# Gated cross-attention with a top-2 expert layer on eight cores: maxima and query projections one step sooner, batch 1's small work later in the expert stage

## The chip, the cores and the metric

The kernel runs on the 8 cores of one Trainium2 chip. Each core takes two of the 16 batches and works alone: no core waits for another. The metric is the device time in microseconds of the slowest core. The kernel before has a median of 382.15 us over 3 runs (381.48 to 382.68).

## The reference, cut to what matters

For each batch there are 256 tokens of 128 numbers and a context of 1601 rows of 128 numbers.

```python
xn = layer_norm(layernorm(x)); cn = layer_norm(context)
q = (xn @ Wq) in 16 heads of 64;  k, v = halves of cn @ Wkv     # one key and value head for all 16
out = softmax(q @ k.T / 8) @ v  -> (256, 1024) @ Wo
out = out + (silu(gate) * h) @ Wff2                             # h, gate = halves of xn @ Wff1
x = x + tanh(g_xattn) * out
z = layernorm(x); probs = softmax(z @ router_w.T); the two best of 8, divided by their sum -> cw
y = sum over e of cw[:, e] * (gelu(z @ w1[e]) @ w2[e])          # w1[e]: 128x512, w2[e]: 512x128
x = x + tanh(g_ffn) * y
```

All 8 experts are computed for all tokens; cw is zero for those not chosen.

## The kernel before, in words

**Attention.** The work of a core is cut into 8 rounds (4 for each batch). A round has 4 heads of 256 tokens, which are 1024 columns of queries, and goes through 13 steps, one for each tile of 128 keys. There are 104 steps, numbered s = 13 r + kt (k0 to k12 below). In a step the two halves of 512 columns go through the same stations. TensorE makes the scores (L1381 with K and the rounded queries QH, L1382 with the rests QL), two steps ahead of the rest (`ahead(s + LAG, ...)`). ScalarE makes the exponentials, once rounded to 16 bits (PH, L573 and L579) and once in 32 bits (L575 and L585). VectorE subtracts the two for the first half (`low_probabilities`, L1023) and GpSimd for the second (L769), which gives PL, and TensorE multiplies PH and PL by the values (`weigh`, L1404 to L1408, 24 small matmuls). From step 91 on VectorE does GpSimd's part too (L1029). TensorE's second scores of a step wait until VectorE has read the bank that they go to, with the previous step's `low_probabilities`.

**The shift of a round.** The exponentials need an upper bound of each query group's scores. It comes from 32 maxima for each round (`("max", r, m)`): TensorE computes a block of scores of 128 queries with 400 keys (L1286), and VectorE takes its maximum over the keys (L979). After a round's 32nd maximum VectorE reduces them further and transposes the result (`group_shift`, L809, L811, L818), and four small DMAs of the SyncE queue (`shift_rows`, L414) put it in a row of QL. The first scores of round r wait for these DMAs.

**The queries of a round.** The job `("q", r)` is a projection of four matmuls (L1183). ScalarE rounds the result (L480) and VectorE takes the rest (L803), two instructions each, and then a DMA of SyncE copies the rounded half (`dup_queries`, L408). The first maximum of the round waits for this DMA.

**The order of the small work.** `_place_jobs` writes down by hand at which step each small job is issued on TensorE: projections of queries and keys, transposes (t, otr, v), the output projection (wo), and the transposes of the router (zt, lt, ltr, cwt, pick). `plan` then puts the maxima of each round in a window of 13 steps that ends at step k`MAX_END` of the round before, 1 to 4 a step, where its table of loads has room. SyncE goes through the same list. A job's result is in one of three banks in turn, which must be read before the bank is used again. ScalarE and VectorE read most jobs one step after TensorE has issued them. Maxima are read in the same step by VectorE.

**Beside this.** `beside(s)` on VectorE normalises the second context in steps 0 to 6 (`norm_context`) and batch 0's tokens for the router in steps 83 to 87 (`norm_tokens`, the lines L908 to L932). In step 7 GpSimd goes on with the second context's moments (`second_moments`, L697 to L719). It waits there for VectorE's first guess of the root, made at the end of step 6 (L897, L900), and its own step 7 of L769 stands behind this wait. The weights of the experts come by two DMAs of GpSimd's queue from 44 us on.

**The expert stage.** It has 16 units q: unit q is expert q mod 8 of batch q div 8. `expert_in` (L1429) is two halves of six matmuls, ScalarE makes the gelus (rounded, and in full, L593 to L604), VectorE takes the rests (`low_hidden` L1034, `low_second` L1039), `expert_out` (L1447) is 12 matmuls, and VectorE weights and adds (`weighted`, L1063, L1067). The small work of batch 1 (its zt, lt, ltr, cwt and pick) stands in between by an order written out by hand, once for each engine. Unit 8 is the first that needs batch 1's tokens, and `weighted(8)` the first that needs its pick.

Of the kernel before, what the change touches and what calls it, by code (L numbers as in the profile page):

```python
# [54 lines left out]
NQ = B * E  # L55
# [11 lines left out]
ALONE = NS - KT  # L67
SPLIT_AT = 3 * KT
LIFT = 22.0
MAX_END = 8  # L70
PRE = KT - 1 - MAX_END
EARLY = 10
VSPLIT = [(0, 7), (7, KT)]
# [18 lines left out]
def _place_jobs():  # L92
    def at(r, kt, *job):
        FIXED.setdefault(r * KT + kt, []).append(job)

    for r in range(R):
        if r + 1 < R:
            at(r + 1, 2, "otr", r)
        if r + 2 < R:
            at(r, 6, "q", r + 2)  # L100
    for m in range(NK):
        at(1, (1, 4, 8, 11)[m], "t", m)
        at(2, (0, 1, 3, 4)[m], "kv", m)
    for u in range(2):
        at(3, (5, 8)[u], "v", u)

    at(0, 3, "ff2", 0)
    at(0, 7, "ff2", 1)
    at(4, 4, "wo", 0, 0)
    at(4, 7, "wo", 0, 1)  # L110
    at(6, 3, "str", 0)
    at(6, 12, "zt", 0)
    at(7, 1, "lt", 0)
    at(7, 2, "ltr", 0)
    at(7, 10, "cwt", 0)
    at(7, 11, "pick", 0, 0)
    at(7, 12, "pick", 0, 1)

    at(R - 1, 7, "wo", 1, 0)
    FIXED[NS] = [("otr", R - 1), ("wo", 1, 1), ("str", 1), ("pick", 0, 2), ("pick", 0, 3), ("zt", 1), ("lt", 1),  # L120
                 ("ltr", 1), ("cwt", 1), ("pick", 1, 0), ("pick", 1, 1), ("outt", 0), ("pick", 1, 2), ("pick", 1, 3),
                 ("outt", 1)]
# [17 lines left out]
def plan():  # L140
# [8 lines left out]
    for r in range(1, R):  # L149
        window = range(max(0, (r - 1) * KT - PRE), (r - 1) * KT + MAX_END + 1)  # L150
        count = dict.fromkeys(window, 0)
# [28 lines left out]
def build(nc, x, ctx_in, ln, gates_in, Wq, Wkv, Wo, Wff1, Wff2, router_wT, w1, w2, out):  # L180
    stack = ExitStack()
    with stack:
# [202 lines left out]
        with nc.Block() as block:  # L385
# [62 lines left out]
            def _(act):  # L448
# [139 lines left out]
                def gelus(q, half):  # L588
                    if half == 0:
                        act.wait_ge(h_mm, 2 * q + 1)  # L590
                        if q >= 2:
                            act.wait_ge(y_mm, q - 1)
                        nc.scalar.activation(hid_hi[:, q % 2, 0, :], half_bank(NS + q, 0), ACT.Gelu).then_inc(gelu_done, 1)  # L593
                        if q >= 2:
                            act.wait_ge(h_lo_first, q - 1)
                        nc.scalar.activation(P32[:, q % 2, 0:CH], half_bank(NS + q, 0), ACT.Gelu).then_inc(gelu_done, 1)  # L596
                    else:
                        act.wait_ge(h_mm, 2 * q + 2)
                        nc.scalar.activation(hid_hi[:, q % 2, 1, :], half_bank(NS + q, 1), ACT.Gelu).then_inc(gelu_done, 1)
                        if q >= 2:  # L600
                            act.wait_ge(h_lo_second, q - 1)
                        else:
                            act.wait_ge(lo_rest, NS - 1 + q)
                        nc.scalar.activation(P32[:, q % 2, CH:GC], half_bank(NS + q, 1), ACT.Gelu).then_inc(gelu_done, 1)  # L604
# [16 lines left out]
                def evacuate_late(*job):  # L621
                    evacuate(job, AT[job][1])
# [7 lines left out]
                gelus(4, 0)  # L630
                evacuate_late("pick", 0, 3)
                gelus(4, 1)
                evacuate_late("zt", 1)
                gelus(5, 0)
                gelus(5, 1)
                evacuate_late("lt", 1)
                gelus(6, 0)
                gelus(6, 1)
                gelus(7, 0)
                gelus(7, 1)  # L640
                evacuate_late("ltr", 1)
                gelus(8, 0)
                gelus(8, 1)
                evacuate_late("cwt", 1)
                gelus(9, 0)
                evacuate_late("pick", 1, 0)
                gelus(9, 1)
                evacuate_late("pick", 1, 1)
                gelus(10, 0)
                evacuate_late("pick", 1, 2)  # L650
                gelus(10, 1)
                evacuate_late("pick", 1, 3)
                for q in range(11, NQ):
                    gelus(q, 0)
                    gelus(q, 1)

# [127 lines left out]
            def _(dve):  # L784
# [247 lines left out]
                def low_hidden(q):  # L1032
                    dve.wait_ge(gelu_done, 4 * q + 2)
                    dve.tensor_tensor(hid_lo[:, q % 2, 0, :], P32[:, q % 2, 0:CH], hid_hi[:, q % 2, 0, :],  # L1034
                                      ALU.subtract).then_inc(h_lo_first, 1)

                def low_second(q):
                    dve.wait_ge(gelu_done, 4 * q + 4)
                    dve.tensor_tensor(hid_lo[:, q % 2, 1, :], P32[:, q % 2, CH:GC], hid_hi[:, q % 2, 1, :],  # L1039
                                      ALU.subtract).then_inc(h_lo_second, 1)  # L1040
# [83 lines left out]
                def evacuate_late(*job):  # L1124
                    evacuate(job, AT[job][1])
# [13 lines left out]
                for part in (2, 3, 4):  # L1139
                    norm_tokens(1, part)  # L1140
                weighted(2)
                evacuate_late("zt", 1)
                low_hidden(4)
                low_second(4)
                low_hidden(5)
                weighted(3)
                low_second(5)
                evacuate_late("ltr", 1)
                low_hidden(6)
                weighted(4)  # L1150
                low_second(6)
                low_hidden(7)
                weighted(5)
                low_second(7)
# [24 lines left out]
            def _(pe):  # L1179
# [233 lines left out]
                def expert_in(q, u):  # L1413
                    e, b = expert_of(q)
                    if b == 0 and u == 0:
                        pe.wait_ge(w_split, 2 * e + 2)
                    if e == 0 and u == 0:
                        here = AT[("zt", b)][1]
                        pe.wait_ge(job_bank(here)[1], here // JRING + 1)

                    if 2 * q + u >= SRING:
                        pe.wait_ge(gelu_done, 2 * (2 * q + u - SRING + 1))
                    else:
                        await_bank_read(2 * (NS + q) + u - SRING)
                    for k in (2 * u, 2 * u + 1):
                        bank = half_bank(NS + q, u)[:, k % 2 * N:(k % 2 + 1) * N]
                        ws = slice(k * P, (k + 1) * P)
                        for j, (w, z) in enumerate(((w1_hi, z_hi), (w1_hi, z_lo), (w1_lo, z_hi))):
                            mm = pe.matmul(bank, w[:, e, ws], z[:, tokens_of(b)], start=(j == 0), stop=(j == 2))  # L1429
                    mm.then_inc(h_mm, 1)  # L1430

                def expert_out(q):
                    e, b = expert_of(q)
                    if q >= 2:
                        pe.wait_ge(y_used, q - 1)
                    else:
                        pe.wait_ge(o_evac, 2 * R)
                    for k in range(NB):
                        half, cols = k // 2, slice(k % 2 * N, (k % 2 + 1) * N)
                        if k == 0:  # L1440
                            pe.wait_ge(h_lo_first, q + 1)
                        elif k == 2:
                            pe.wait_ge(h_lo_second, q + 1)
                        hi, lo = (h[:, q % 2, half, cols] for h in (hid_hi, hid_lo))
                        ws = slice(k * P, (k + 1) * P)
                        for j, (w, h) in enumerate(((w2_hi, hi), (w2_hi, lo), (w2_lo, hi))):
                            mm = pe.matmul(expert_output(q), w[:, e, ws], h,  # L1447
                                           start=(k == 0 and j == 0), stop=(k == NB - 1 and j == 2))
                    mm.then_inc(y_mm, 1)
# [39 lines left out]
                def side_late(*job):  # L1489
                    side(job, AT[job][1])  # L1490
# [15 lines left out]
                expert_out(3)  # L1506
                expert_in(5, 0)
                expert_in(5, 1)
                side_late("zt", 1)
                expert_out(4)  # L1510
                expert_in(6, 0)
                side_late("lt", 1)
                side_late("ltr", 1)
                expert_in(6, 1)
                expert_out(5)
                for q in range(6, NQ):
                    if q == 9:
                        side_late("pick", 1, 0)
                        side_late("pick", 1, 1)
                        side_late("outt", 0)  # L1520
                    if q == 10:
                        side_late("pick", 1, 2)
                        side_late("pick", 1, 3)
                    if q + 1 < NQ:
                        expert_in(q + 1, 0)
                        expert_in(q + 1, 1)
                    if q == 8:
                        side_late("cwt", 1)
                    expert_out(q)
                side_late("outt", 1)  # L1530


# [23 lines left out]
```

## Time and profile before

| what | value |
|---|---|
| median of 3 runs | 382.15 us |
| the profiled execution, its own time | 384.74 us |
| its span on the slowest core (core 7) | 383.0 us |
| spans of the cores | 376.0 to 383.0 us |
| PE, busy share of the span | 90% |
| DVE (VectorE) | 77% |
| ACT (ScalarE) | 78% |
| POOL (GpSimd) | 44% |
| maxima on VectorE (L979), mean of one | 569 ns |

How it is read: the views below are of core 7, in microseconds from the start of its span. PE is TensorE, PEld its weight load, SPq the SyncE queue. The slowest core alone sets the time. Round 0 starts at 43 us, round 7 at 290 us and the expert stage at 318 us.

### The profile page before, as it was taken

What the parts mean: (1) busy time and instruction counts of PE and PEld (TensorE: products, weight loads), DVE (VectorE), ACT (ScalarE), POOL (GpSimd) and SP (SyncE); (2) the same over time, 40 slices, a digit from 0 to 9 for tenths busy, and PEclk for the clock granted to TensorE, in tenths of its full rate; (3) what the DMA queues carried; (4) which work ended last, traced back from release to release, by engine and by line L of the source; (5) the groups of instructions that cost most, each with busy time, mean ns of one, the idle gap of its engine ahead of it and who ended that gap; (6) DMA issues with size and microseconds to landing.
All of it is one profiled execution on the core that took longest, in us unless ns stands there. A gap on an engine that the chain in (4) does not pass through costs nothing.

```text
span 383.0 us, 9566 instructions; the slowest of 8 cores (376.0 to 383.0 us)
## 1 busy us (share of the span) xinstructions
PE 344.6 (90%) x3802; PEld 277.4 (72%) x3802; DVE 296.3 (77%) x650; ACT 298.0 (78%) x574; POOL 170.4 (44%) x199
## 2 busy tenths in 40 slices
PE   0589796988999999999999999999979999979995
PEld 0455475776887768788788778878756778969894
DVE  3769795748888879888987798899894766677675
ACT  1475755748999999899987789988868989668782
POOL 3116623466766534487676577777742000000000
PEclk9999989889999999999999999999998999999999
DMA  6433095010001003000100100010000000000000
GB/s 174 139 72 113 11 268 163 3 27 3 2 2 30 2 2 74 2 3 3 30 3 0 29 2 3 10 22 2 2 2 3 3 2 2 0 3 0 15 2 15
DMA packets 6584, 11.85 MB, mean 31 GB/s; under 512 B 1290, under 2 KB 4108, under 8 KB 6540
## 3 DMA queue, kind: packets, MB, share of 16 engines
q1 hardware_dynamic: 5196, 6.98, 7.2%
q0 software_dynamic: 1056, 4.19, 4.1%
q8 instruction: 30, 0.49, 0.6%
q10 hardware_dynamic: 288, 0.07, 0.1%
q14 instruction: 14, 0.11, 0.1%
HBM read 8.00 MB, written 0.26 MB: 22 GB/s over the span
## 4 chain that ended last, share of the span: by engine, by line
PE 65%; DVE 12%; ACT 7%; issue 5%; DMA 4%; SPq 3%; DVEq 2%; POOL 1%; POOLq 1%; ACTq 0%
PE PS L1381 11%; PE PS L1382 9%; PE PS L1286 9%; PE PS L1429 5%; PE PS L1447 5%; PE PS L1404 5%; PE PS L1408 4%; PE PS L1406 4%; SPq L414 3%; DVE cm L979 2%; DMA QL<-mxT 2%; PE PS L1240 2%; PE PS L1318 2%; DMA ctx_sb<-ctx_dram 2%; DVE PL L1023 2%
## 5 line engine op out<-in xcount | busy, mean ns | idle before, releaser
L979 DVE TENSOR_REDUCE cm<-PS 128x1 f32<-128x400 f32 x224 | 121.1, 569 | 34.0 <-PE PS L1286 32.3
L769 POOL TENSOR_TENSOR PL<-P,PH 128x512 f16<-128x512 f32 (+1 forms) x91 | 105.6, 1160 | 83.2 <-ACT P L585 78.6
L1381 PE MATMUL PS<-QH,K 128*128 128x512 f32 (+1 forms) x208 | 97.6, 469 | 6.4 <-DVE PL L1023 3.8
L1404 PEld LDWEIGHTS PS<-VH,PH 128*128 128x128 f16 (+1 forms) x832 | 75.8, 98 | 26.9 <-issue 15.8
L1404 PE MATMUL PS<-VH,PH 128*128 128x65 f16 (+1 forms) x832 | 89.6, 197 | 5.8 <-POOL PL L769 5.0
L1406 PE MATMUL PS<-VL,PH 128*128 128x64 f16 (+1 forms) x832 | 88.6, 194 | 0.0
L1408 PE MATMUL PS<-VH,PL 128*128 128x65 f16 (+1 forms) x832 | 88.3, 195 | 0.0
L579 ACT ACTIVATE PH<-PS 128x512 f16<-128x512 f32 (+1 forms) x104 | 62.0, 597 | 31.4 <-PE PS L1382 30.3
L1382 PE MATMUL PS<-QL,K 128*128 128x512 f32 (+1 forms) x208 | 83.4, 401 | 0.0
L1023 DVE TENSOR_TENSOR PL<-PS,PH 128x512 f16<-128x512 f32 (+1 forms) x104 | 70.8, 681 | 9.0 <-ACT PS L575 8.4
L1408 PEld LDWEIGHTS PS<-VH,PL 128*128 128x128 f16 (+1 forms) x832 | 77.5, 99 | 0.0
L1406 PEld LDWEIGHTS PS<-VL,PH 128*128 128x128 f16 (+1 forms) x832 | 77.5, 100 | 0.0
L1286 PE MATMUL PS<-K,QH 128*128 128x400 f32 x224 | 69.2, 359 | 2.5 <-DVE QL L803 0.8
L573 ACT ACTIVATE PH<-PS 128x512 f16<-128x512 f32 (+1 forms) x104 | 62.5, 601 | 7.9 <-PE PS L1382 7.6
L575 ACT ACTIVATE PS<-PS 128x512 f32<-128x512 f32 (+1 forms) x104 | 63.3, 609 | 0.0
L585 ACT ACTIVATE P<-PS 128x512 f32<-128x512 f32 (+1 forms) x104 | 61.6, 593 | 0.0
L1286 PEld LDWEIGHTS PS<-K,QH 128*128 128x128 f32 x224 | 42.5, 191 | 18.5 <-DVE cm L979 3.3
L1381 PEld LDWEIGHTS PS<-QH,K 128*128 128x128 f32 (+1 forms) x208 | 39.1, 188 | 15.1 <-DVE PL L1023 5.5
L1382 PEld LDWEIGHTS PS<-QL,K 128*128 128x128 f32 (+1 forms) x208 | 39.5, 190 | 3.3 <-issue 0.9
L760 POOL TENSOR_TENSOR w_lo<-w_raw,w_hi 128x256 fp32r<-128x256 f32 x32 | 23.5, 736 | 0.0
L1447 PE MATMUL PS<-QH,w_hi 128*128 128x256 f32 x64 | 18.8, 294 | 2.6 <-DVE QL L1034 2.1
L1429 PE MATMUL PS<-z_hi,w_hi 128*128 128x256 f32 x64 | 18.9, 296 | 0.4 <-ACT P L596 0.4
(198 smaller groups left out, 521.7 us busy)
## 6 DMA issues: line engine op xcount, KB each, us to landing
w_raw<-w_dram POOLq DMA_DIRECT2D x2, 2048.0 KB, 16.9
QH<-QH SPq DMA_DIRECT2D x8, 256.0 KB, 2.9
K<-K SPq DMA_DIRECT2D x2, 416.0 KB, 3.9
ctx_sb<-ctx_dram SPq DMA_DIRECT2D x3, 256.0 KB, 6.1
ctx_sb<-ctx_dram SPq DMA_DIRECT2D x1, 768.0 KB, 6.2
wq_sb<-Wq_dram SPq DMA_DIRECT2D x1, 512.0 KB, 7.0
w_raw<-Wff_dram SPq DMA_DIRECT2D x1, 512.0 KB, 8.8
wo_sb<-Wo_dram SPq DMA_DIRECT2D x1, 512.0 KB, 10.6
```

Source lines behind the costliest of these rows:

```text
L573: nc.scalar.activation(PH[0:kp, s % PRING, 0:CH], half_bank(s, 0)[0:kp, :], ACT.Exp, scale=SCALE).then_inc(exp_done, 1)
L575: nc.scalar.activation(half_bank(s, 0)[0:kp, :], half_bank(s, 0)[0:kp, :], ACT.Exp, scale=SCALE).then_inc(exp_done, 1)
L579: nc.scalar.activation(PH[0:kp, s % PRING, CH:GC], half_bank(s, 1)[0:kp, :], ACT.Exp, scale=SCALE).then_inc(exp_done, 1)
L769: nc.gpsimd.tensor_tensor(PL[0:kp, s % PRING, CH:GC], P32[0:kp, s % 2, CH:GC], PH[0:kp, s % PRING, CH:GC], ALU.subtract).then_inc(lo_rest, 1)
L979: dve.tensor_reduce(cm[:, m // MC, m % MC:m % MC + 1], bank[:, 0:MCHUNKS[m % MC][1]], AX.X, ALU.max).then_inc(free, 1)
L1023: dve.tensor_tensor(PL[0:kp, s % PRING, 0:CH], half_bank(s, 0)[0:kp, :], PH[0:kp, s % PRING, 0:CH], ALU.subtract).then_inc(lo_dve, 1)
L1286: mm = pe.matmul(bank[:, 0:w], QH[:, col:col + P], K1[r // G][:, c0:c0 + w], start=True, stop=True)
L1381: pe.matmul(bank, K1[b][:, ks], QH[:, c0:c0 + CH], start=True, stop=False)
L1382: pe.matmul(bank, K2[b][:, ks], QL[:, c0:c0 + CH], start=False, stop=True).then_inc(scores_done, 1)
L1404: pe.matmul(O[:, half, o0:o0 + DH + 1], hi, VH[0:kp, b, kt, :], start=(kt == 0 and k == 0), stop=False, skip_group_check=True)
L1406: pe.matmul(O[:, half, o0:o0 + DH], hi, VL[0:kp, b, kt, :], start=False, stop=False, skip_group_check=True)
L1408: mm = pe.matmul(O[:, half, o0:o0 + DH + 1], lo, VH[0:kp, b, kt, :], start=False, stop=(kt == KT - 1), skip_group_check=True)
```

## The change

The windows of all maxima and the projections of the queries move by one step. One transpose of the values (`("v", 0)`) moves by two. In the expert stage the orders of TensorE, ScalarE and VectorE are rewritten for batch 1's small work. No instruction is added or removed.

```diff
-MAX_END = 8
+MAX_END = 7
 PRE = KT - 1 - MAX_END
...
-            at(r, 6, "q", r + 2)
+            at(r, 5, "q", r + 2)
...
-        at(3, (5, 8)[u], "v", u)
+        at(3, (3, 8)[u], "v", u)
...                                    # ScalarE, expert stage
                 gelus(4, 1)
-                evacuate_late("zt", 1)
                 gelus(5, 0)
                 gelus(5, 1)
-                evacuate_late("lt", 1)
+                evacuate_late("zt", 1)
                 gelus(6, 0)
                 gelus(6, 1)
+                evacuate_late("lt", 1)
                 gelus(7, 0)
                 gelus(7, 1)
                 evacuate_late("ltr", 1)
                 gelus(8, 0)
                 gelus(8, 1)
+                gelus(9, 0)
+                gelus(9, 1)
                 evacuate_late("cwt", 1)
-                gelus(9, 0)
+                gelus(10, 0)
                 evacuate_late("pick", 1, 0)
...                                    # and so on: each pick one unit later
...                                    # VectorE, expert stage
                 weighted(2)
-                evacuate_late("zt", 1)
                 low_hidden(4)
                 low_second(4)
                 low_hidden(5)
                 weighted(3)
                 low_second(5)
-                evacuate_late("ltr", 1)
+                evacuate_late("zt", 1)
                 low_hidden(6)
                 weighted(4)
                 low_second(6)
+                evacuate_late("ltr", 1)
...                                    # TensorE, expert stage
                 expert_in(5, 1)
+                expert_out(4)
                 side_late("zt", 1)
-                expert_out(4)
                 expert_in(6, 0)
-                side_late("lt", 1)
-                side_late("ltr", 1)
                 expert_in(6, 1)
                 expert_out(5)
+                side_late("lt", 1)
                 for q in range(6, NQ):
+                    if q + 1 < NQ:
+                        expert_in(q + 1, 0)
+                        expert_in(q + 1, 1)
+                    if q == 6:
+                        side_late("ltr", 1)
                     if q == 9:
                         side_late("pick", 1, 0)
...
-                    if q + 1 < NQ:
-                        expert_in(q + 1, 0)
-                        expert_in(q + 1, 1)
+                    expert_out(q)
                     if q == 8:
                         side_late("cwt", 1)
-                    expert_out(q)
                 side_late("outt", 1)
```

What `plan` makes of it, in maxima a step (the q marks the step with the queries' projection):

| steps | before | after |
|---|---|---|
| 0 to 4 | 2 1 1 3 3 | 3 2 2 3 4 |
| 5 to 9 | 3 3q 3 3 2 | 3q 2 3 3 3 |
| 18 to 21 | 4 3q 1 3 | 3q 2 2 3 |
| 31 to 34 | 3 3q 2 2 | 3q 2 2 3 |
| 57 to 60 | 1 3q 3 1 | 3q 2 3 1 |
| 84 to 86 | 3 3 2 | 3 2 0 |
| round 0 in all | 29 | 33 |
| rounds 1 to 5 in all | 164 | 163 |
| round 6 in all | 21 | 18 |

## Rows read from the trace of the kernel before

**Rows 1.** The view of the cores: span, mean granted clock.
```profile
core 1: 378.6 us, clock 0.994
core 7: 383.0 us, clock 0.981
```
**Rows 2.** Busy time by stretch, core 7: us, then PE, PEld, DVE, ACT, POOL; clock.
```profile
64.00:91.00 27.00, 21.64 (x215) 17.49 (x215) 15.21 (x31) 15.29 (x30) 15.35 (x30) 0.87 0.05 12
277.00:291.00 14.00, 11.26 (x138) 8.45 (x137) 10.16 (x27) 9.00 (x18) 5.86 (x6) 0.88 0.01 1
```
**Rows 3.** The view of waits: who waited for whom, us, times, longest.
```profile
PEld PS L1381 <- DMA QL<-mxT: 3.6, 5, 1.0
PE PS L1381 <- DMA QL<-mxT: 1.2, 3, 0.5
```
**Rows 4.** Chain of waits at the start of round 1: start, us, what.
```profile
88.37 1.74 DMA QL<-mxT
90.15 0.50 PE PS L1381
```
**Rows 5.** TensorE's timeline: a round's start (step 26); then three steps' first scores.
```profile
123.03 0.51 PE L1381 MATMUL PS<-QH,K 128*128 128x512 f32 x1 [0.53 <-DMA QL<-mxT]
...
236.36 0.47 PE L1381 MATMUL PS<-QH,K 128*128 128x512 f32 x1
...
238.73 0.40 PE L1381 MATMUL PS<-QH,K 128*128 128x512 f32 x1
...
240.85 0.40 PE L1381 MATMUL PS<-QH,K 128*128 128x512 f32 x1
```
**Rows 6.** The page's part 6, DMA issues: KB each, us to landing.
```profile
QH<-QH SPq DMA_DIRECT2D x8, 256.0 KB, 2.9
```
**Rows 7.** SyncE's timeline: the queries of round 4.
```profile
150.16 0.51 SPq L408 DMA_DIRECT2D QH<-QH  x1
```
**Rows 8.** TensorE's timeline: the first maxima of round 4.
```profile
153.74 0.53 PE L1286 MATMUL PS<-K,QH 128*128 128x400 f32 x2
```
**Rows 9.** GpSimd's timeline, steps 4 and 7; idle before, and what ended it.
```profile
65.30 1.15 POOL L769 TENSOR_TENSOR PL<-P,PH 128x512 f16<-128x512 f32 x1 [3.37 <-issue]
...
74.94 0.21 POOL L713 TENSOR_TENSOR kwork<-kroot 128x13 f32<-128x13 f32 x1 [3.85 <-DVE kroot L900]
```
**Rows 10.** VectorE's timeline, steps 6 and 7.
```profile
74.69 0.17 DVE L900 TENSOR_SCALAR kroot<-kroot 128x13 int32<-128x13 int32 x1
...
75.95 1.38 DVE L803 TENSOR_TENSOR QL<-PS,QH 64x512 fp32r<-64x512 f32 x2
```
**Rows 11.** TensorE's timeline, step 87.
```profile
286.24 0.68 PE L1381 MATMUL PS<-QH,K 128*128 128x512 f32 x1 [1.99 <-DVE PL L1023]
```
**Rows 12.** VectorE's timeline, steps 85 and 86.
```profile
281.32 0.16 DVE L925 SCALAR_TENSOR_TENSOR zroot<-zvar,zroot 128x2 f32<-128x2 f32 x1
281.56 0.69 DVE L1023 TENSOR_TENSOR PL<-PS,PH 128x512 f16<-128x512 f32 x1
...
284.34 1.07 DVE L925 SCALAR_TENSOR_TENSOR zroot<-zvar,zroot 128x2 f32<-128x2 f32 x1
```
**Rows 13.** GpSimd's timeline, the same stretch.
```profile
281.39 1.15 POOL L769 TENSOR_TENSOR PL<-P,PH 128x512 f16<-128x512 f32 x1 [1.01 <-ACT P L585]
284.25 1.15 POOL L769 TENSOR_TENSOR PL<-P,PH 128x512 f16<-128x512 f32 x1 [1.70 <-ACT P L585]
```
**Rows 14.** TensorE's timeline, expert stage.
```profile
341.09 0.36 PE L1447 MATMUL PS<-QH,w_hi 128*128 128x256 f32 x1 [1.62 <-DVE QL L1034]
...
344.35 0.26 PE L1345 MATMUL PS<-ident,logT 8*128 8x8 f32 x2 [0.55 <-ACT logT L554]
...
355.43 0.36 PE L1447 MATMUL PS<-QH,w_hi 128*128 128x256 f32 x1 [0.51 <-DVE QL L1034]
```
**Rows 15.** VectorE's timeline, expert stage.
```profile
338.88 0.42 DVE L1067 TENSOR_TENSOR acc<-acc,cnT 128x256 f32<-128x256 f32 x1
339.92 0.42 DVE L1011 TENSOR_TENSOR z_lo<-PS,z_hi 128x256 fp32r<-128x256 f32 x1 [0.62 <-ACT z_hi L552]
```

More of the change, by code:

```diff
@@ L643, in _ @@
                 gelus(8, 1)
+                gelus(9, 0)
+                gelus(9, 1)
                 evacuate_late("cwt", 1)
-                gelus(9, 0)
+                gelus(10, 0)
                 evacuate_late("pick", 1, 0)
-                gelus(9, 1)
+                gelus(10, 1)
                 evacuate_late("pick", 1, 1)
-                gelus(10, 0)
+                gelus(11, 0)
                 evacuate_late("pick", 1, 2)
-                gelus(10, 1)
+                gelus(11, 1)
                 evacuate_late("pick", 1, 3)
-                for q in range(11, NQ):
+                for q in range(12, NQ):
                     gelus(q, 0)
```

## The prediction

> **What bounds the kernel now.** I read the view of the cores first. Core 7 ends 4.4 us after core 1, at a lower mean clock [rows 1]. The slow stretch is then found in the busy times by stretch: from 64 to 91 us TensorE is busy for 21.6 of 27 us at a granted clock of 0.87 (some of that time at the lower of its two levels, 1.2 GHz), and from 277 to 291 us for 11.3 of 14 us at 0.88 [rows 2]. Between these stretches TensorE is nearly always busy, so there only its own work and short waits count. The reader is to see in the other groups what ends each wait: a DMA with the shift at the start of a round [rows 3 to 5], GpSimd in round 0 [rows 9], VectorE in step 87 [rows 11], and VectorE again in the expert stage [rows 14]. No work is added or taken away, so the forecast is the sum of waits that go and waits that come.
>
> **Part 1: the shift comes a step sooner.** In rounds 1 to 6 the first scores wait for the four small DMAs. TensorE stands still before them 3 times, 1.2 us in all, and its weight load 5 times, 3.6 us in all [rows 3]. The last of these DMAs lands 1.74 us after its issue at 88.37, and the scores start at 90.15 [rows 4]; in round 2 the wait is 0.53 us [rows 5]. A step with two maxima takes 2.12 us (238.73 to 240.85) [rows 5]. Issued 2.1 us sooner, every shift lands ahead of need, for the longest wait is 1.0 us. The gain lies between 1.2 us (TensorE's own idle time) and 3.6 us (the loader's, part of which passes under running matmuls). I take 1.7.
>
> **Part 2: the queries' copy.** Its distance to the first maximum that needs it is three steps before and after, but those steps hold less. For round 4 the copy is issued at 150.16 [rows 7], takes 2.9 us [rows 6], and the first maximum starts at 153.74 [rows 8]: 0.7 us to spare. The three steps after hold the same seven maxima there, so it still fits; where a job leaves the three steps (rounds 3 and 5), the spare time falls further. I cost it at 0, hidden under steps of 2.1 us each. If the cover goes, each 0.1 us missing costs as much in each of five rounds: up to 1.5 us for 0.3 us.
>
> **Part 3: fewer collisions in rounds 1 to 5.** A step with three maxima took 2.37 us (236.36 to 238.73), one with two 2.12 us [rows 5], so a maximum is worth 0.25 us of a step. Rounds 1 to 5 hold one maximum fewer: -0.25. The rests of the queries take VectorE 1.38 us [rows 10], and they now stand in a step with two maxima in place of one with up to three, and no longer beside wo(0,1) or the values' transposes. Where this was late, up to one such 1.38 us goes; where the banks fill anew, as much comes. I take -0.6 for the whole part, between -1.6 and +1.1.
>
> **Part 4: round 0.** It gets four maxima more. Three fall in steps 0 to 2, where VectorE also takes the second context's statistics: up to 3 x 0.48 = 1.4 us (0.48 is the time from one maximum's start to the next, twice 0.48 for each x2 row). But in step 4 GpSimd stands for 3.37 us behind its own queue ("issue"), ahead of 65.30, with VectorE long done [rows 9]. On the core that sets the time this covers the 1.4. On a core without this wait it is paid, and such cores have some time to spare. The maxima of steps 4 and 9 cost 0.25 each. The real price is in steps 6 and 7. GpSimd's step 7 waits 3.85 us for the guess of the root, made by VectorE at 74.69 after step 6's maxima [rows 9, 10]. After the change the queries of round 2 are issued in step 5. So their rests, 1.38 us, go on VectorE inside step 6, ahead of the guess, with one maximum fewer (-0.48), and they wait there for ScalarE's two roundings and for TensorE's projection. Followed through, the guess comes 1.4 us later, and 1.75 with step 4's fourth maximum. In the kernel before, these rests ran at 75.95 while TensorE stood still for GpSimd anyway, so nothing is given back. Queued behind the waiting GpSimd instruction is its product for step 7, and TensorE waits for that. Sum: +2.25. Bounds: 0 (if the rests slip behind the guess) and 4.0 (2.25, and a longer still time that brings the lower clock on this core for longer, at most half of the 3.85 us wait). With some of that clock I take +2.5.
>
> **Part 5: steps 84 to 88.** VectorE does batch 0's norm here, and three of its maxima in 84 to 86 go to earlier rounds. TensorE waits 1.99 us at 286.24 for VectorE [rows 11], and the clock falls after it [rows 2]. Step 86 now holds no maxima and no shift: 2 x 0.48 + 0.75 us go. Step 85 has one maximum fewer (-0.48) but gets the shift (+0.75).
> The row shows more: the two-column update L925 took 0.16 us at 281.32 and 1.07 us at 284.34 [rows 12]. The second ended at 285.41, within 0.01 us of the end of GpSimd's product that began at 284.25 [rows 13].
> The Trainium skill, "SBUF — State Buffer", section "Who interferes with whom", says that a VectorE instruction with two SBUF inputs is blocked by a GpSimd instruction that reads SBUF, for the whole of it. By that rule the block does not go with the shift, but moves to the L925 that now comes behind it.
> In rows: without the shift ahead of it L925 began at 281.32, 0.07 us ahead of GpSimd's product at 281.39 [rows 12, 13]; with a maximum less and the shift more it begins near 281.55, inside that product, and ends with it at 282.54. The next subtraction then begins at 282.6 in place of 281.56 [rows 12], 1.1 us late. Step 86 is free of maxima and gives back 2.7: net -1.65 at the matmul of 286.24, and -0.65 more for round 7's start, with the clock less fallen. I take -2.3. Without the moved block it would be -3.4; with the block and the clock as before -1.0.
>
> **Part 6: expert stage.** TensorE waited 1.62 us for the rests of unit 4, which stood on VectorE behind batch 1's z_lo, itself waiting for ScalarE [rows 14, 15]. Now they follow `weighted(2)`, which ends at 339.30 [rows 15]. One subtraction later, about 340.0 to 340.1, unit 4's output can start, in place of 341.09: -1.0. The two transposes of the logits waited 0.55 us for ScalarE [rows 14]; now six or more matmuls lie between: -0.6. The output of unit 8 waited 0.51 us behind the router's chain at 355.43 [rows 14]; that chain stays last there (ScalarE's two table loads are in it), but it starts with all else 1.6 us sooner, and the cwt transposes leave the front of the output: -0.4. The pick matrices come one unit later and still two units ahead of need. Sum -2.0, between 0 and the waits' whole 2.7.
>
> **Sum.** -1.7 + 0 - 0.6 + 2.5 - 2.3 - 2.0 = -4.1 us. On the profiled execution that is 384.74 - 4.1 = 380.6 (its span 383.0 to 378.9); it ran 2.6 us above the median of the runs shown, on a core with an unusually low clock, so the forecast goes from the median: 382.15 - 4.1 = 378.05, say 378.1 us.
>
> **Rivals.**
> - *The gains are hidden.* The clock falls in step 87 as before (-1.0), the waits give their floor (-1.2), part 3 gives 0, the expert stage gives the first term alone (-1.0), round 0 costs 2.5: -0.7, 381.4 us. For it: one late instruction on VectorE is enough to stop TensorE [rows 11]. Against it: TensorE is the engine that is named in every wait that goes.
> - *Slower: the job banks fill.* VectorE now has, in k5 to k8, 3, 2, 2 and 3 maxima with the queries' rests second in line. If it enters k6 late, TensorE stands behind a full ring, once in each of rounds 0 to 5. The price is at most the rests' 1.38 us for each. With six times 1.2 us, +7.2 - 4.1 = +3.1: 385.2 us. It decides from 0.7 us a round. Against it: the same four steps hold no more work than before.
> - *Round 0 costs nothing.* If the guess of the root isn't late and the block on VectorE doesn't move, 382.15 - 1.7 - 0.6 - 3.4 - 2.0 = 374.45 us. Against it: the order on VectorE puts the rests ahead of the guess.
> - *The expert stage's change does not do what it says*: the rests are freed, but the stage ends by the router's chain to unit 8, so that its start is all that moves, and nothing is won. Then -2.1: 380.05 us. Against it: the chain starts from the logits, which come sooner.
>
> **How the numbers follow.** The forecast 0.53 (own range 376.3 to 379.8), hidden gains 0.13, slower 0.08, round 0 free 0.14, expert stage dead 0.12. A measurement of this kernel tells 0.3% (1.15 us) from no change: faster is below 381.0, slower above 383.3. Faster: 0.53 + 0.14 + 0.12 = 0.79, less a little for their upper tails, 0.78. Same 0.14, slower 0.08. The range leaves out the slower case and the lower half of the free one: 375.2 to 381.6 us.
>
> **What would show it.** Right: no wait of L1381 for the DMA of QL; the guess of the root some 1.5 us later against the start of round 0, and a longer wait of L1404 for L769 in step 7; L925 of about 1 us in step 85 and none in 86; TensorE's wait before step 87's scores under 1 us; about 0.85 us of wait ahead of unit 4's output and none at L1345; the time from the first L1429 to the last L1447 2.0 us shorter. Wrong: waits of L1286 for QH's copy or for L803 in several rounds, or an expert stage of the old length.

## The result and the profile after

| | before | after |
|---|---|---|
| median | 381.88 us (4 runs) | 377.53 us (4 runs) |
| lowest to highest | 381.48 to 382.68 | 376.53 to 378.65 |
| profiled execution: span of the slowest core | 383.0 (core 7) | 375.8 (cores 1 and 6) |
| rounds 6 and 7 together, all cores | 62.5 | 60.2 (four cores), 61.5 (four cores) |
| expert stage, first `expert_in` to last `expert_out` | 60.28 | 58.44 |

The ratio after to before is 0.9883 with an interval of 0.985 to 0.9917: 4.35 us less. Forecast were 378.1 us, in the range 375.2 to 381.6.

The change adds two lines ahead of the code in question, so L1381 of before is L1383 here, L1023 is L1025, L769 is L771, L925 is L927, L1447 is L1449. The first view is that of the cores, as [rows 1]: span and mean granted clock.

```profile
core 0: 369.2 us, clock 0.999
core 1: 375.8 us, clock 0.984
core 3: 373.4 us, clock 0.994
core 7: 369.1 us, clock 0.999
```

The cores do the same work and lie 6.7 us apart. The reader is to see that the clock explains a part of it and something else the rest (core 3). Both come below.

Next, the waits of core 1, as [rows 3]: engine and line, what it waited for; us in total, times, longest. In the whole view no row names the DMA of QL, on this core or any other. The rows of TensorE for the lines in question:

```profile
PEld PS L1383 <- DVE PL L1025: 6.1, 14, 2.1
PE PS L1406 <- POOL PL L771: 4.2, 3, 2.6
PE PS L1383 <- DVE PL L1025: 3.8, 5, 2.0
...
PE PS L1449 <- DVE QL L1036: 1.7, 2, 1.0
```

TensorE's timeline of core 1, at the places of [rows 9, 11, 14]: start, us, instruction, and in brackets the idle time before it and what ended it.

```profile
76.79 0.20 PE L1406 MATMUL PS<-VH,PH 128*128 128x65 f16 x1 [2.65 <-POOL PL L771]
...
272.04 0.51 PE L1383 MATMUL PS<-QH,K 128*128 128x512 f32 x1 [0.63 <-DVE PL L1025]
...
274.90 0.50 PE L1383 MATMUL PS<-QH,K 128*128 128x512 f32 x1 [0.39 <-DVE PL L1025]
...
278.82 0.80 PE L1383 MATMUL PS<-QH,K 128*128 128x512 f32 x1 [1.99 <-DVE PL L1025]
...
334.77 0.36 PE L1449 MATMUL PS<-QH,w_hi 128*128 128x256 f32 x1 [0.97 <-DVE QL L1036]
341.16 0.29 PE L1347 MATMUL PS<-ident,logT 8*128 8x8 f32 x2
348.31 0.36 PE L1449 MATMUL PS<-QH,w_hi 128*128 128x256 f32 x1 [0.74 <-DVE QL L1036]
```

The wait for GpSimd in round 0 got longer. The wait of 1.99 us for VectorE's subtraction is as long as in [rows 11], but it stands one step earlier: there it was ahead of the second scores that TensorE issues in step 87, here it is ahead of those of step 86, where 0.38 us stood before. The logits' transposes (L1347) start without a wait, and unit 4's output waits 0.97 us in place of 1.62 [rows 14].

**How the stages are compared.** Round 0 differs by up to 5 us from core to core and from run to run, the other stages hardly. So I cut the timelines at the first L1381 (L1383) of each step and took the median interval of the eight cores. Scores run two steps ahead, so the interval from step s+2's first scores to step s+3's is the work of step s. A round in the table goes from the first scores of its first step to those of the next round. That gives, in us:

| stretch | before | after | difference |
|---|---|---|---|
| round 0, cores without clock loss or GpSimd's long stall | 39.9 (pieced together) | 41.0 | +1.1 |
| round 1 | 32.9 | 32.0 | -0.9 |
| round 2 | 35.25 | 35.1 | -0.15 |
| round 3 | 31.9 | 31.9 | 0 |
| round 4 | 34.74 | 33.42 | -1.3 |
| round 5 | 30.7 | 30.9 | +0.2 |
| rounds 6 and 7 | 62.5 | 60.2 or 61.5 | -2.3 or -1.0 |
| expert stage | 60.28 | 58.44 | -1.84 |

No core of before had a round 0 free of both, so 39.9 is pieced together from undisturbed pieces of several cores (11.8 + 5.8 + 8.2 + 14.1). The sum is -3.9 for a core whose clock falls at the wait of step 86, and -5.2 for one whose clock doesn't.

### The profile page after: what moved, and what is told of

Read it like the earlier page. It is cut to its first block, busy times and chain, and to the rows that moved or that the text cites. A ratio compares the mean times of both kernels' runs of the same rounds, so it can differ in the third digit from the quotient of the medians.

```text
span 375.8 us, 9566 instructions; the slowest of 8 cores (369.1 to 375.8 us)
## 1 busy us (share of the span) xinstructions
PE 341.7 (91%) x3802; PEld 276.8 (74%) x3802; DVE 295.9 (79%) x650; ACT 297.9 (79%) x574; POOL 170.4 (45%) x199
## 4 chain that ended last, share of the span: by engine, by line
PE 67%; DVE 13%; ACT 7%; issue 5%; DVEq 2%; POOL 2%; DMA 2%; POOLq 1%; SPq 0%; ACTq 0%
PE PS L1383 12%; PE PS L1384 10%; PE PS L1288 9%; PE PS L1406 5%; PE PS L1410 5%; PE PS L1408 5%; PE PS L1449 4%; PE PS L1431 4%; DVE PL L1025 2%; PE PS L1242 2%; DVE cm L981 2%; POOL PL L771 2%; PE PS L1320 2%; DMA ctx_sb<-ctx_dram 2%; PE PS L1185 2%
## 5 line engine op out<-in xcount | busy, mean ns | idle before, releaser
L771 POOL TENSOR_TENSOR PL<-P,PH 128x512 f16<-128x512 f32 (+1 forms) x91 | 105.6, 1161 | 77.8 <-ACT P L585 74.8
L1383 PE MATMUL PS<-QH,K 128*128 128x512 f32 (+1 forms) x208 | 96.6, 464 | 5.2 <-DVE PL L1025 3.8
L1025 DVE TENSOR_TENSOR PL<-PS,PH 128x512 f16<-128x512 f32 (+1 forms) x104 | 70.8, 681 | 9.6 <-ACT PS L575 9.1
L1288 PE MATMUL PS<-K,QH 128*128 128x400 f32 x224 | 68.0, 356 | 2.0 <-DVE cm L981 0.7
L1383 PEld LDWEIGHTS PS<-QH,K 128*128 128x128 f32 (+1 forms) x208 | 38.9, 187 | 12.2 <-DVE PL L1025 6.1
L1449 PE MATMUL PS<-QH,w_hi 128*128 128x256 f32 x64 | 18.9, 295 | 2.1 <-DVE QL L1036 1.7
```

Of the source, the lines that this page charges most:

```text
L771: nc.gpsimd.tensor_tensor(PL[0:kp, s % PRING, CH:GC], P32[0:kp, s % 2, CH:GC], PH[0:kp, s % PRING, CH:GC], ALU.subtract).then_inc(lo_rest, 1)
L1025: dve.tensor_tensor(PL[0:kp, s % PRING, 0:CH], half_bank(s, 0)[0:kp, :], PH[0:kp, s % PRING, 0:CH], ALU.subtract).then_inc(lo_dve, 1)
L1288: mm = pe.matmul(bank[:, 0:w], QH[:, col:col + P], K1[r // G][:, c0:c0 + w], start=True, stop=True)
L1383: pe.matmul(bank, K1[b][:, ks], QH[:, c0:c0 + CH], start=True, stop=False)
```

## The experiments

Four kernels ran together on one chip, which also ran the kernel before 13 times (median 383.3 us, 380.5 to 386.9). Its time scattered more than in the first comparison, so the ratios carry wide intervals, and the lengths of the stages decide. The changed kernel didn't run in this comparison. A difference to its 377.53 us is one between two comparisons, in which the kernel before had 381.88 and 383.3 us.

### One: the expert stage's orders alone

```diff
 (against the changed kernel)
-MAX_END = 7
+MAX_END = 8
-            at(r, 5, "q", r + 2)
+            at(r, 6, "q", r + 2)
-        at(3, (3, 8)[u], "v", u)
+        at(3, (5, 8)[u], "v", u)
```

> Only the expert stage's orders are changed; all rounds are as before. Theory (the two halves add up): the expert stage, from the first L1429 to the last L1447, goes from 60.28 to 58.44 us on every core, and nothing else moves: about 380.0 us, -1.84 against before. Rival (the stage is shorter only because it starts in another phase of the engines, after a shorter round 7): it stays near 60.3 us here and the time near 381.9.

Measured: 381.78 us, ratio 0.9947 (0.991 to 0.9983), so -2.0 us by the ratio and -1.5 by the medians. The median lies near the rival's 381.9, but the kernel before ran at 383.3 us here; the ratio and the stages speak for the theory. The expert stage takes 58.43 to 58.48 us on every core. Rounds 1 to 7 are those of before: round 4 has 34.73 and rounds 6 and 7 have 62.5, or 61.25 on two cores whose clock did not fall. The waits of core 1 and TensorE's timeline of its expert stage:

```profile
PEld PS L1383 <- DMA QL<-mxT: 3.8, 5, 1.2
...
PE PS L1383 <- DMA QL<-mxT: 1.4, 3, 0.7
```
```profile
339.94 0.36 PE L1449 MATMUL PS<-QH,w_hi 128*128 128x256 f32 x1 [0.97 <-DVE QL L1036]
```

The waits for the shift's DMAs are back, and unit 4 waits 0.97 us as in the full change. The expert stage's gain is its own, and doesn't hang on an earlier start or on the rounds. The rival that the stage ends by the router's chain anyway fell.

### Two: the rounds alone

```diff
 (against the kernel before; its expert orders stay)
-MAX_END = 8
+MAX_END = 7
-            at(r, 6, "q", r + 2)
+            at(r, 5, "q", r + 2)
-        at(3, (5, 8)[u], "v", u)
+        at(3, (3, 8)[u], "v", u)
```

> Only the rounds are changed (maxima, queries, one transpose of the values); the expert stage is as before. Theory: an expert stage of 60.3 us, rounds 1 to 7 as in the changed kernel (32.0, 35.1, 31.9, 33.4, 30.9, and 60.2 or 61.5 for rounds 6 and 7 together, by whether the clock falls in step 87): about -2.5 us, 379.4. Rival: with the expert stage as before the gain of the rounds is lost in its waits: 381 to 382.

Measured: 378.07 us, ratio 0.9853 (0.9792 to 0.9914). The expert stage is back at 60.25 to 60.29 us, rounds 1 to 5 are those of the full change to 0.05 us (32.0, 35.1, 31.9, 33.4, 30.9), rounds 6 and 7 take 60.2 or 61.5. TensorE's timeline of core 3:

```profile
328.97 0.36 PE L1447 MATMUL PS<-QH,w_hi 128*128 128x256 f32 x1 [1.62 <-DVE QL L1034]
332.23 0.26 PE L1345 MATMUL PS<-ident,logT 8*128 8x8 f32 x2 [0.55 <-ACT logT L554]
```

Both are the waits of [rows 14], to the digit. So the two halves of the change are independent, stage by stage. The times alone would not have shown it: this kernel's median lies only 0.5 us above that of the full change, in another comparison, where the expert stage is worth 1.84. What blurs them is round 0, which took 41.0 to 44.7 us here and 41.0 to 45.3 after.

### Three: the guess of the root ahead of step 6's work

```diff
-                    if s < 7:
+                    if s < 6:
                         norm_context(s)
...                                    # ahead of step 6's maxima
+                        if s == 6:
+                            norm_context(6)
```

> The changed kernel, with the guess of the root (L897 and L900 of before) at the head of step 6 on VectorE, ahead of the maxima and of the queries' rests. Theory (in round 0 GpSimd's product of step 7 is late because this guess stands behind step 6's other work): TensorE's wait of 2.65 us in step 7 goes, and with it the lower clock at 77 us on the cores that had it: round 0 shorter by 2.0 to 2.6 us, 1.3 more where the clock stays up; about 375 us. Rival (the product is late by GpSimd's own chain of small operations and its queue): the wait keeps at least 1.5 us, and the time falls by under 1 us.

Measured: 373.4 us, ratio 0.9716 (0.9665 to 0.9768). By the medians that is 4.1 us less than the changed kernel, by the two ratios to the kernel before 6.4 us; the two come from different comparisons, so the lengths of the stages tell the gain. The interval from step 9's first scores to round 1's falls from 13.82 to 11.0 us on all cores (15.5 on those where the clock fell before). VectorE's timeline of the changed kernel, core 1, step 6:

```profile
71.20 0.58 DVE L981 TENSOR_REDUCE cm<-PS 128x1 f32<-128x402 f32 x1 [0.34 <-PE PS L1288]
71.69 1.38 DVE L805 TENSOR_TENSOR QL<-PS,QH 64x512 fp32r<-64x512 f32 x2
73.10 0.57 DVE L981 TENSOR_REDUCE cm<-PS 128x1 f32<-128x400 f32 x1
73.60 0.17 DVE L899 TENSOR_SCALAR kroot<-kvar 128x13 int32<-128x13 int32 x1
73.84 0.18 DVE L902 TENSOR_SCALAR kroot<-kroot 128x13 int32<-128x13 int32 x1
```

The rests of the queries stand ahead of the guess, as part 4 had it. GpSimd waits for the guess, and its step 7 stands behind the wait:

```profile
74.09 0.21 POOL L715 TENSOR_TENSOR kwork<-kroot 128x13 f32<-128x13 f32 x1 [3.80 <-DVE kroot L902]
...
75.58 1.15 POOL L771 TENSOR_TENSOR PL<-P,PH 128x512 f16<-128x512 f32 x1
```

With the guess moved, VectorE and GpSimd of core 1 of the third kernel:

```profile
67.57 0.17 DVE L899 TENSOR_SCALAR kroot<-kvar 128x13 int32<-128x13 int32 x1
67.81 0.17 DVE L902 TENSOR_SCALAR kroot<-kroot 128x13 int32<-128x13 int32 x1
67.99 0.58 DVE L981 TENSOR_REDUCE cm<-PS 128x1 f32<-128x402 f32 x1
68.49 1.38 DVE L805 TENSOR_TENSOR QL<-PS,QH 64x512 fp32r<-64x512 f32 x2
```
```profile
68.07 0.21 POOL L715 TENSOR_TENSOR kwork<-kroot 128x13 f32<-128x13 f32 x1 [0.98 <-DVE kroot L902]
...
69.56 1.16 POOL L771 TENSOR_TENSOR PL<-P,PH 128x512 f16<-128x512 f32 x1
```

Two tiny instructions (0.41 us in all), queued behind the rests and the maxima, held TensorE up for 2.65 us in the changed kernel. GpSimd's wait falls from 3.80 to 0.98 us, and TensorE has no wait above 0.15 us in this stretch. The rival, by which at least 1.5 us of the wait would have stayed, fell.

### Four: no norm beside the shift in step 85

```diff
-                        if b == 0 and after_str <= s < after_str + 5:
-                            norm_tokens(b, s - after_str)
+                        if b == 0 and after_str <= s < after_str + 6 and s != after_str + 2:
+                            norm_tokens(b, s - after_str - (s > after_str + 2))
```

> The changed kernel, with the token norm's parts 2 to 4 one step later (steps 86 to 88 in place of 85 to 87), so that no two-input SBUF operation of VectorE stands behind the shift in step 85. Theory (VectorE's update is blocked by GpSimd's product, and that, not the amount of VectorE's work, makes TensorE's wait of 1.99 us in step 87): no 1.07 us update in step 85, TensorE's wait there falls to 0.5 us or less, rounds 6 and 7 together 59.0 to 59.3 us on cores without a lower clock, against 60.2. Rival (the stall is the sum of VectorE's work in steps 84 to 86, wherever the parts stand, or a block that only moves to step 86): rounds 6 and 7 together stay within 0.4 us of 60.2.

Measured: 376.02 us, ratio 0.9784 (0.9734 to 0.9833). By the medians that is 1.5 us less than the changed kernel, by the ratios 3.8 us, again from different comparisons. Rounds 6 and 7 take 59.0 us on all eight cores, and no core's clock falls there. The changed kernel, VectorE and then GpSimd, core 1, as [rows 12, 13]:

```profile
273.91 0.16 DVE L927 SCALAR_TENSOR_TENSOR zroot<-zvar,zroot 128x2 f32<-128x2 f32 x1
...
276.54 0.31 DVE L924 SCALAR_TENSOR_TENSOR zvar<-zroot,zhalf 128x1 f32<-128x1 f32 x2
276.93 1.07 DVE L927 SCALAR_TENSOR_TENSOR zroot<-zvar,zroot 128x2 f32<-128x2 f32 x1
278.08 0.69 DVE L1025 TENSOR_TENSOR PL<-PS,PH 128x512 f16<-128x512 f32 x1
```
```profile
276.83 1.15 POOL L771 TENSOR_TENSOR PL<-P,PH 128x512 f16<-128x512 f32 x1 [1.01 <-ACT P L585]
```

The update L927 takes 1.07 us, from 0.10 us after GpSimd's product has begun to 0.02 us after it has ended; the subtraction L1025 comes behind it, and TensorE's scores at 278.82 wait for that. They are the second scores of TensorE's step 86; the expectation above puts this wait into step 87, where the kernel before has it. The fourth kernel, core 7, VectorE, GpSimd and TensorE:

```profile
276.85 0.21 DVE L820 STREAM_TRANSPOSE mxT<-mx 128x32 f32<-128x32 f32 x1
276.99 0.65 DVE L1025 TENSOR_TENSOR PL<-PS,PH 128x512 f16<-128x512 f32 x1
277.55 1.03 DVE L924 SCALAR_TENSOR_TENSOR zvar<-zroot,zhalf 128x1 f32<-128x1 f32 x2
278.67 0.16 DVE L927 SCALAR_TENSOR_TENSOR zroot<-zvar,zroot 128x2 f32<-128x2 f32 x1
```
```profile
277.28 1.16 POOL L771 TENSOR_TENSOR PL<-P,PH 128x512 f16<-128x512 f32 x1 [1.01 <-ACT P L585]
```
```profile
277.69 0.50 PE L1383 MATMUL PS<-QH,K 128*128 128x512 f32 x1 [0.40 <-DVE PL L1025]
```

The block is still there. It has moved to L924 (1.03 us for two in place of 0.31), of which the first ends within 0.02 us of the product, at 278.46. But the subtraction is now ahead of it, and TensorE waits 0.40 us in place of 1.99. What counts is what stands behind a blocked instruction, not whether there is one.

The edit doesn't part the block from the work itself. It took 1.54 us from ahead of the subtraction (276.54 to 278.08 in the changed kernel). By the rows 0.9 us of that is the block (1.07 in place of 0.16), and 0.6 us is what the norm's part takes anyway. So an estimate from these rows is that the part without a block would have left TensorE a wait of about 1.1 us.

## Why the prediction was right, and where its terms were not

**Part 1, the shift: its wait costed well, a second gain left out.** No score waits for the DMAs of QL any more. The gain was costed at 1.7 of 1.2 to 3.6 us. Over the starts of rounds 1 to 6 the last two intervals before the round fell by 3.7 us (1.15 + 0.99 + 0.48 + 0.28 + 0.34 + 0.46), and their steps hold as many maxima as before, or one more. Taken apart, these are two gains.

The wait for the DMAs ended the last interval. That one fell by 2.1 us in all (0.67 + 0.75 + 0.24 + 0.29 + 0.00 + 0.16, rounds 1 to 6). Only at the start of round 5 had nothing waited for the DMAs, and there it didn't fall. So the term itself came out at 2.1 us, near the 1.7 and between TensorE's own idle time (1.2) and the loader's (3.6): the larger part of the loader's wait did pass under running matmuls.

The other 1.6 us (0.48 + 0.24 + 0.24 - 0.01 + 0.34 + 0.30) fell in the interval before it, where no wait for a DMA stood. The forecast has no term for this. At the end of round 0 it was a wait of 0.47 us for VectorE's subtraction, and the shift's own work on VectorE (0.7 us) stood right ahead of that. Before, core 7, TensorE and VectorE:

```profile
86.81 0.51 PE L1381 MATMUL PS<-QH,K 128*128 128x512 f32 x1 [0.47 <-DVE PL L1023]
```
```profile
85.46 0.19 DVE L809 TENSOR_REDUCE mx<-cm 128x8 f32<-128x32 f32 x1
...
85.97 0.21 DVE L818 STREAM_TRANSPOSE mxT<-mx 128x32 f32<-128x32 f32 x1
86.10 0.65 DVE L1023 TENSOR_TENSOR PL<-PS,PH 128x512 f16<-128x512 f32 x1
```

After the change this work stands a step earlier, and the wait is gone. That the other starts gained by the same way is argued from this row; no run moved the shift without the queries.

**Part 2, the queries' copy: as costed.** No maximum waits for the copy in the waits of any core. How much time it has to spare was not tried.

**Part 3, fewer collisions: not there as a gain.** Forecast -0.6. Taking the two last intervals out, rounds 1 to 5 changed by +0.3 us in all: a step that got the queries took 0.5 to 1.05 us more, the one that lost them 0.7 to 0.9 less, a step with a maximum more or less 0.1 to 0.3. One real collision went: the step with wo(0,1), right behind the one that held the queries before, fell from 4.79 to 4.14 us with three maxima in both. In it TensorE had waited for the rests of the queries. Before, core 7:

```profile
216.19 0.45 PE L1286 MATMUL PS<-K,QH 128*128 128x400 f32 x1 [0.50 <-DVE QL L803]
```

After, TensorE itself has no such wait there. That this row makes the 0.65 us is likely, but no run put the queries back alone.

**Part 4, round 0: the total right, by two misses.** Up to round 0's k11 the undisturbed pieces add up to +2.3 us, where the working had 2.25 before the part for the clock. The pieces are 0.62 up to step 1, 0.61 for steps 2 and 3, 0.18 for steps 4 to 6 and 0.92 for steps 7 and 8. The guess of the root is late as forecast, but by less: it came 1.0 to 1.3 us later against the first scores of step 6 (9.75 in place of 8.4 to 8.8, cores without a disturbance), where 1.4 was forecast. TensorE's wait rose from 1.84 to 2.65 us, and steps 4 to 8 together cost 1.1 us, not 1.75 and more. The rests in L805 ahead of L902 show why the guess is late. Steps 0 to 2, on the other hand, cost 1.0 us, of the 1.4 that the forecast called covered by GpSimd's stall and left out of the sum. The step that failed is this overlap: the maxima stand ahead of the stall in step 4, and core 3, which has the stall, paid the same 1.0 us.

**Part 5, steps 84 to 88: the move of the block exact, its wait not named, the clock split.** VectorE's update of 1.07 us now stands in step 85, step 86's takes 0.16, as forecast. The subtraction behind the block starts 3.93 us after the one before it (274.15 to 278.08 on core 1); before it was 2.85 us (278.71 to 281.56 on core 7), so it is 1.1 us late, as forecast. The wait before step 87's scores is gone, which by the letter is the forecast's "under 1 us". But the forecast doesn't say that the late subtraction makes a wait of 1.98 or 1.99 us on all cores one step earlier, ahead of the scores of step 86.

The sum -2.3 holds on four cores and -1.0, the value for the block with the clock as before, on the four others. Since the slowest cores (1 and 6) are among the latter, -1.0 is what the profiled time got. The term was thus too large by 1.3 us. The first experiment shows that the other 1.3 us are the clock's and can come without the new rounds: there, with the rounds of before, the clock stayed up on two cores, and their rounds 6 and 7 took 61.25 us in place of 62.5. Like compared with like, the new order gives 1.0 us (62.5 to 61.5, and 61.25 to 60.2). But the clock also fell less often with it. In the profiles with the rounds of before it fell here on 14 of 16 cores, with the new rounds and the same wait on 8 of 24 (changed kernel 4, second experiment 4, third none). Why, no run shows.

The Trainium skill, "SBUF — State Buffer", section "Who interferes with whom", says that a VectorE instruction with two SBUF inputs contends with a GpSimd instruction that reads SBUF. The trace agrees in that L927's 1.07 us ends within 0.02 us of L771, and in that the block followed the instructions when these were moved (1.03 us at L924).

**Part 6, expert stage: -1.84 where -2.0 was forecast.** Its pieces: unit 4's wait 1.62 to 0.97, and its output starts 0.9 us sooner after the stage's start (forecast -1.0); the logits' 0.55 gone (-0.6). Unit 8's piece had the wrong reason. Its wait rose, from 0.51 to 0.74. What went in its place is a wait that the rows had not held, that of unit 9's input for ScalarE. Before, core 7:

```profile
353.72 0.39 PE L1429 MATMUL PS<-z_hi,w_hi 128*128 128x256 f32 x1 [0.43 <-ACT P L596]
```

TensorE's idle time in the stage fell from 3.55 to 2.15 us, by 0.65 + 0.55 + 0.43 - 0.23. The 0.44 us that are left of the 1.84 are in no idle time of TensorE; they may be in the loader's, whose idle time fell from 7.2 to 5.3 us, but no run shows it.

**The sum.** Forecast -1.7 + 0 - 0.6 + 2.5 - 2.3 - 2.0 = -4.1. Measured, for a core whose clock falls at the wait of step 86: -3.7 + 0 + 0.3 + 2.3 - 1.0 - 1.84 = -3.9. The mechanisms of parts 1, 4, 5 and 6 were there, but that the total came so near is luck. Part 1's miss of 2.0 us, of which 1.6 are the gain without a term, stood against parts 3 and 5, which missed 0.9 and 1.3 the other way.

Of the rivals, "hidden gains" had the right value for part 5. The job banks didn't fill more than before: the loader waits for the rests of the queries (L805) 2.8 us in 6 places, before 2.6 us in 5, and TensorE itself 0.3 us once, before 0.8 us in two places.

**A faster kernel.** The third and the fourth edit each beat both kernels, the third at 373.4 us. They act in different stretches (steps 7 and 86), so I expect them to add, but the two together, and unit 4's last 0.97 us, were not run.

## What to carry to other kernels

Before moving work one step ahead, list what stands behind it on each engine and which tiny instruction another engine waits for: here two instructions of 0.2 us each, in the wrong place of an order, cost 2.65 us, more than half of what the whole change won (0.8 of it came with the change). Cost a wait for a DMA between TensorE's own idle time and the loader's: here 1.2 and 3.6 us stood in the view, and the intervals that ended with it fell by 2.1. When a total comes out right, cut the stages apart and check every term. And when one core's early stage scatters by 4 us, compare lengths of stages over all cores, not times.

## What the runs showed of the hardware

**The same idle time, two clocks.** TensorE's wait in step 86 was 1.98 or 1.99 us on all cores of the changed kernel, but the granted clock fell on cores 1, 2, 5 and 6 only. Busy time by stretch, cores 0 and 1 (columns as in [rows 2]):

```profile
269.00:283.00 14.00, 11.55 (x168) 8.54 (x164) 9.13 (x23) 11.36 (x24) 6.27 (x6) 1.00 0.01 3
```
```profile
269.00:283.00 14.00, 10.99 (x127) 8.44 (x123) 11.07 (x31) 9.38 (x20) 7.72 (x8) 0.88 0.01 1
```

A fall costs 1.3 us there. With a wait of the same length it fell on all eight cores of the kernel before, on six in the first experiment, on four in the second and on none in the third. In the fourth, with a wait of 0.40 us, none fell either. What decides it between 1.98 us and 1.98 us, no run here tells.

**GpSimd stands still without a visible cause, for a time that differs by core.** In step 4 of round 0 ("issue" is a wait for nothing that the profile shows), cores 3 and 0 of the changed kernel:

```profile
63.74 1.15 POOL L771 TENSOR_TENSOR PL<-P,PH 128x512 f16<-128x512 f32 x1 [2.95 <-issue]
```
```profile
60.96 1.16 POOL L771 TENSOR_TENSOR PL<-P,PH 128x512 f16<-128x512 f32 x1 [0.33 <-issue]
```

TensorE then waits 2.71 us on core 3 and not at all on core 0, and the third kernel has such a stall too, of 3.19 us, on one core (its slowest). In the kernel before two cores have it (2.93 and 3.37 us). Of the 4.2 us by which core 3 is longer than core 0, the interval with the stall holds 3.25 us and the next one 0.75, in which core 3's clock fell behind the wait (0.50 from 66 to 68 us, 1.00 on core 0). It wasn't in the change and no experiment touched it. On a core that has it, it is the largest wait left in round 0 once the guess is moved.
